# A spiking step and a mixture of experts on one core: four kinds of TensorE and VectorE steps change their place in the program order

**Trace summary.** How to read it: one execution, slowest core, us unless ns; L and a number is a source line. 1 busy time by engine, 2 the same in 40 slices (tenths; PEclk the granted TensorE clock), 3 DMA queues, 4 the chain that set the end, 5 groups by cost and what they waited for, 6 DMA issues and landing times.

```text
span 334.9 us, 6758 instructions
## 1 busy us (share of the span) xinstructions
PE 306.2 (91%) x1948; PEld 277.5 (83%) x1948; DVE 218.1 (65%) x512; ACT 172.7 (52%) x303; POOL 156.5 (47%) x180
## 2 busy tenths in 40 slices
PE   0599999989998799879999899999999989999995
PEld 0488888868886699879999899999999868888884
DVE  4888879789878998459744344544431197866662
ACT  5759863973667475835555465756555211212020
POOL 3401115878864047546777777777777200000000
PEclk9999999997999999979999999999999999999999
DMA  6899665467996335433676565555322489847011
GB/s 188 166 360 205 170 140 162 134 203 162 307 185 206 98 95 143 146 112 120 169 221 208 181 216 176 171 177 173 135 104 110 135 297 339 284 154 219 2 63 63
DMA packets 36353, 57.79 MB, mean 173 GB/s; under 512 B 7520, under 2 KB 22880, under 8 KB 36320
## 3 DMA queue, kind: packets, MB, share of 16 engines
q1 hardware_dynamic: 27056, 30.03, 30.4%
q0 software_dynamic: 9264, 27.34, 27.3%
HBM read 33.15 MB, written 24.20 MB: 171 GB/s over the span
## 4 chain that ended last, share of the span: by engine, by line
PE 70%; DVE 12%; issue 6%; DMA 5%; POOL 3%; ACT 3%; SPq 1%; DVEq 0%; POOLq 0%; ACTq 0%
PE ps_d L1244 14%; PE ps L1217 12%; PE ps L1219 12%; PE ps L1218 12%; POOL x_slots L434 2%; PE ps L1411 2%; PE ps_d L1411 2%; PE ps L1370 2%; PE ps_t L1217 1%; DVE front L777 1%; PE ps_d L1370 1%; PE ps_r L1219 1%; DVE x L783 1%; PE ps_t L1219 1%; PE ps_r L1217 1%
## 5 line engine op out<-in xcount | busy, mean ns | idle before, releaser
L434 POOL DMA_INDIRECT x_slots<-base,slot_i x64 | 68.0, 1063 | 40.8 <-issue 22.8
L1217 PE MATMUL ps<-w_hi,parts 128*128 x192 | 58.7, 306 | 3.7 <-DVE parts L1156 1.3
L1244 PE MATMUL ps_d<-w_down,works 128*128 128x256 f32 x240 | 56.3, 386 | 1.6 <-DVE works L1133 1.6
L1219 PE MATMUL ps<-w_lo,parts 128*128 x192 | 54.7, 285 | 0.0
L1218 PE MATMUL ps<-w_hi,parts 128*128 x192 | 54.4, 283 | 0.0
L1217 PE MATMUL ps<-x_hi,w_hi 128*128 128x512 f32 x128 | 54.0, 422 | 0.0
L1244 PEld LDWEIGHTS ps_d<-w_down,works 128*128 128x128 f32 x240 | 46.3, 195 | 8.8 <-DVE works L1133 2.0
L580 ACT ACTIVATE works<-ps 128x512 f32<-128x512 f32 x32 | 19.0, 594 | 65.9 <-PE ps L1219 64.2
L1219 PE MATMUL ps<-x_lo,w_hi 128*128 128x512 f32 x128 | 51.2, 400 | 0.0
L1218 PE MATMUL ps<-x_hi,w_lo 128*128 128x512 f32 x128 | 51.0, 398 | 0.0
L449 POOL DMA_INDIRECT y_rows<-front,y_row x40 | 39.2, 981 | 12.2 <-issue 10.4
(11 more groups left out here) (156 smaller groups left out, 645.8 us busy)
## 6 DMA issues: line engine op xcount, KB each, us to landing
xg<-x_slots SPq DMA_DIRECT2D x72, 129.0 KB
w_lo<-w_all POOLq DMA_DIRECT2D x9, 512.0 KB, 6.5
front<-y_rows SPq DMA_DIRECT2D x9, 512.0 KB, 5.5
x<-x_t SPq DMA_DIRECT2D x16, 256.0 KB, 5.1
xg<-w_all POOLq DMA_DIRECT2D x8, 512.0 KB, 7.7
out<-base SPq DMA_DIRECT2D x16, 256.0 KB, 2.8
xg<-y_rows SPq DMA_DIRECT2D x7, 512.0 KB, 4.7
x_slots<-zeros SPq DMA_DIRECT2D x1, 1024.0 KB, 8.7
```

The lines of the kernel that those rows point to most:

```text
L434: nc.gpsimd.indirect_dma_start(x_slots, bass.IndirectOffsetOnAxis(ap=slot_i[:, k, r * RT + t:r * RT + t + 1], axis=0), base[:, rows_at(g) ...
L1217: nc.tensor.matmul(out, x_hi, w_hi, start=start, stop=False, skip_group_check=True)
L1219: return nc.tensor.matmul(out, x_hi, w_lo, start=False, stop=stop, skip_group_check=True)
L1244: last = nc.tensor.matmul(ps_d[t // 2][:, (t % 2) * C:(t % 2 + 1) * C], hid_of(g, b)[:, t * P:(t + 1) * P], w_down[:, b * C:(b + 1) * C], ...
```

**Starting point.**

- time, median of 3 (lowest, highest): 338.25 us (337.38, 339.94)
- the profiled execution: its time: 337.02 us
- its span, first to last instruction: 334.9 us
- PE busy: 306.2 us, 91% of the span
- DVE, ACT, POOL busy: 218.1, 172.7, 156.5 us
- mean granted TensorE clock: 0.99 of 2.4 GHz
- groups 0 to 3 end, first expert step: 104.4 us
- last expert product down: 258.0 us

**Computes.**

```
# layer 0: integrate and fire
rates  = relu(x) * 0.001
c      = cond[:, None, :] + cumsum(rates, axis=1)
fl     = floor(c)
x      = x + (fl - previous fl) / 0.001
# layer 1: shared expert and 8 routed experts, two for each token
shared = silu(xf @ w1) * (xf @ w3) @ w2             # 256 -> 512 -> 256
s      = sigmoid(concat(xf, cond) @ router_W)       # 8 scores
top 2 of s + router_bias; gates = their s / their sum
h      = gelu(xf @ W1e[e]);  y = h @ W2e[e]         # 256 -> 256 -> 256
x      = x + (shared + sum of gate * y) / 3
```

**Patch.**

- `ranks(1)` stood between the two halves of `up(2, 3)`, and stands after both now. `ranks(2)` moves from the end of expert step 1 to the end of step 2, `ranks(3)` from the end of step 8 to step 9, between the products up and the transposes of line 1411.
- Step 1's transposes go to the bank `ps[3]` instead of `ps_d[0]`, so the wait for `finish(3)` (`s_base`), which frees `ps_d`, stands ahead of step 3's transposes instead of step 1's.
- `to_rows(2, 1)` moves behind `down(1, 1)`, and its `copy_rows(2, 1)` on ACT behind `split(2)`.
- The first late unit stands at (4, 7) instead of (4, 3); of groups 4, 5, 6 and 7, which had 4, 5, 4 and 3 units, each has 1, 5, 5 and 5 now, and unit 15 is the last, at (7, 7).

```diff
-        ps_x, ps_h = [ps[0], ps_d[0]], [ps[2], ps_d[1]]
+        ps_x = [ps[0], ps[3]] + [ps[0], ps_d[0]] * (STEPS // 2 - 1)
+        ps_h = [ps[2], ps_d[1]]
...
# ACT, beside(1, at)
-                    elif at == 6:
-                        copy_rows(2, 1)
                     elif at == 7:
                         split(2)
+                        copy_rows(2, 1)
                         copy_rows(3, 0)
...
# ACT line 700, DVE line 1156, PE line 1370: ps_x[s % 2] becomes ps_x[s]
...
# DVE, fill_late
-                n = {(4, 3): 0, (4, 4): 1, (4, 5): 2, (4, 7): 3, (5, 1): 4, (5, 3): 5, (5, 4): 6, (5, 5): 7,
-                     (5, 7): 8, (6, 1): 9, (6, 3): 10, (6, 5): 11, (6, 7): 12, (7, 1): 13, (7, 3): 14,
-                     (7, 5): 15}.get((g, at))
+                n = {(4, 7): 0, (5, 1): 1, (5, 3): 2, (5, 4): 3, (5, 5): 4, (5, 7): 5, (6, 1): 6, (6, 3): 7,
+                     (6, 4): 8, (6, 5): 9, (6, 7): 10, (7, 1): 11, (7, 3): 12, (7, 4): 13, (7, 5): 14,
+                     (7, 7): 15}.get((g, at))
...
# PE, shared(g)
-                if g == 2:
-                    up(2, 3, (0,))
-                    ranks(1)
-                    up(2, 3, (1,))
-                else:
-                    up(g, 3)
+                up(g, 3)
                 if g == 0:
                     to_rows(1, 0)
-                elif g == 1:
-                    to_rows(2, 1)
+                elif g == 2:
+                    ranks(1)
                 elif g == 3:
                     to_rows(5, 1)
                 down(g, 1)
                 if g == 0:
                     to_rows(1, 1)
+                elif g == 1:
+                    to_rows(2, 1)
                 down(g, 2)
...
# PE, experts_beside(s), at the end of step s
-                if s == 1:
+                if s == 2:
                     ranks(2)
...
-                elif s == 8:
-                    ranks(3)
...
# PE, experts()
-                    if s == 1:
+                    if s == 3:
                         pe.wait_ge(s_base, 2 * NS)
...
                     if s == 6:
                         to_rows(7, 1)
+                    elif s == 9:
+                        ranks(3)
                     if 2 <= s <= STEPS + 1:
```

More of the change, by code:

```diff
@@ L700, in experts @@
                         after(act_e, s_eup, s - 1)
-                        nc.scalar.activation(xt_hi[s % 2].rearrange("p c s -> p (c s)"), ps_x[s % 2][:, :],
+                        nc.scalar.activation(xt_hi[s % 2].rearrange("p c s -> p (c s)"), ps_x[s][:, :],
                                              ACT.Copy).then_inc(s_exhi, 1)
@@ L1155, in experts @@
                         after(dve, s_eup, s - 1)
-                        nc.vector.tensor_tensor(xt_lo[s % 2].rearrange("p c s -> p (c s)"), ps_x[s % 2][:, :],
+                        nc.vector.tensor_tensor(xt_lo[s % 2].rearrange("p c s -> p (c s)"), ps_x[s][:, :],
                                                 xt_hi[s % 2].rearrange("p c s -> p (c s)").bitcast(F32),
@@ L1369, in to_channels @@
                     for c in range(CC):
-                        last = nc.tensor.transpose(ps_x[s % 2][:, c * 2 * P + u * P:c * 2 * P + (u + 1) * P],
+                        last = nc.tensor.transpose(ps_x[s][:, c * 2 * P + u * P:c * 2 * P + (u + 1) * P],
                                                    xg[:, s % XR, u, c * P:(c + 1) * P], ident)
```

**After the run.** Faster: a run takes 0.84% less time than it did.

| | before | after |
|---|---|---|
| median of 20 executions of each | 336.58 us | 334.02 us |
| lowest, highest | 335.0, 340.94 | 331.71, 336.98 |
| the profiled execution: time, span | 337.02, 334.9 | 335.45, 333.4 |
| its mean granted clock, of 2.4 GHz | 0.990 | 0.994 |

The ratio is 0.9916 (95%: 0.9892 to 0.9939): by it the change takes 2.8 us off (the two medians differ by 2.6), not 7.1. The time of 334.0 lies in the range, but near its upper end, and the size of the gain belongs to the case "within 1%", which had a chance of 0.11. Twenty executions also put the kernel before 1.7 us lower than the three that the prediction started from.

The account below looks back on a forecast made before the run. PE, busy 91% of the span, bounds the kernel, so only its waits and low-clock time can be regained. Terms of 1.7 + 0 + 0 + 3.5 + 1.9 = 7.1 us from 338.25 give 331.2 us; range 329.4 to 334.9.

Parts of the forecast that it names:

- within 1%: Whole kernel: the measured time differs from before by no more than about 1%, 3.4 us; chance 0.11.
- Group 2: ranks(1) behind both halves of up(2, 3): no PE wait, downs at the full clock, 3.1 us gained.
- the sum: All terms over the whole kernel: 1.7 + 0 + 0 + 3.5 + 1.9 = 7.1 us gained.
- Group 3: PE must wait 1.4 us at to_rows(4, 1) for ACT, held by weights 8; 1.7 of 3.1 us remain.
- rival B: ACT's queue takes all of group 2's gain: weights 8 land 1.7 us later; 332.9 us, chance 0.10.
- rival A: Low clock moves, behind group 3's new wait or ranks(2), instead of going; price 1.6 us, 332.8 us, chance 0.14.
- Where the low clock falls: On PE, the clock fell only behind waits of 1.3 and 2.1 us that ranks products followed.
- First expert steps: Step 1's bank and ranks(2): DVE has no gap, so PE's waits move later; 0 us, bounds -0.3 and +1.5.
- rows of group 2: Moving to_rows(2, 1) and its copies, which didn't wait: 0 us, at most 0.4 either way.
- `ranks(3)`: Moved into step 9: PE's 2.1 us wait shrinks to 0.27, 3.5 us gained; PE's wait at step 20 stays 0.7.
- Late units: Unit 0 at (4, 7), behind block 3's product on DVE: no wait ahead of down(4, 3), 1.9 us gained.

Follow-up runs that it names:

- ACT's new order: The changed kernel with split_w(8) placed behind silu(3, 0) and copy_rows(4, 0) in ACT's program: 330.1 us, ratio 0.9807; timed again, 329.9 us, 0.9770.

**Why the prediction was right, and where it failed.**

**Group 2: right.** No wait, `ranks(1)` at 74.05, the downs at 74.74 and at the full clock.

**The number was right, the sum was not.** The sum had 7.1 us and 2.8 were measured. The time fell into the range because the kernel before is faster than its three first executions said.

**Group 3: the step that failed.** The term of 1.7 us came out as a loss of 2.1, below its lower bound of nothing. The prediction wrote: "I take the ACT row as it stands, since nothing ahead of these loads in POOL's order is changed." POOL's order is indeed unchanged, and the issue moved by no more than the noise. But a load's landing is not set by its queue alone. With `ranks(1)` in its old place weights 8 took 7.0 to 7.5 us in six profiled executions; with it moved, 8.4 to 10.4 us in five, and 7.75 and 7.87 in the two that also held the load of x. The prediction had this as rival B, at the right size (1.7 us), with the right neighbour for about half of it in one pair of profiles, and a chance of 0.10. It had the low clock behind the new wait as rival A, with 0.14. It priced them apart, and they came together. That the one feeds the other is likely, not shown: with a wait of 3.1 to 3.3 us in group 3 came 1.2 GHz, with 2.2, 1.5 and 0.5 it did not. One profiled execution of each kernel is what that rests on. That both come had no place in its list. Counted from 57 us on, group 3's end is 2.1 us later than before where it should have been 1.7 sooner: 3.8 us, of which 1.8 are the later landing, 1.7 the low clock. Some 0.2 is the subtraction itself: 89.29 is the chain's time for `to_rows(4, 1)`, while PE's timeline, whose clock ACT's row goes by, starts it at 89.13.

That this term was the miss, and not the gain of group 2, is shown by ACT's new order: with the landing taken off PE's path, the kernel gains 6.5 and 7.8 us in two measurements. That is about the 7.1 of the sum, but not a proof of each term, since this order also takes away the wait of 1.4 us that the sum had left in: 8.5 would be its full worth.

**Where the low clock falls: wrong.** The prediction read four waits and concluded that it fell only where `ranks` follow the wait. It fell with plain waits of 3.1 to 3.3 us in group 3, and behind about 2 at step 20 in two kernels (1.96 and 2.11; not in three others with 2.2 to 2.3 there), and behind `ranks(1)`'s 1.35 it stayed away in two of the seven executions that have it. Behind `ranks(3)`'s 2.1 it came in all five. So `ranks` are not needed for it, and a wait of a given length does not decide it. The Trainium skill (TensorE: Matmul & The Clock Gate, "A second HAM failure mode: psum-queue depth-cycling") tells of a kernel in which short idle times between groups of products, frequent enough, made the clock swing, and names no product that must follow. These traces agree in that one point; how frequent the idle times must be, no run here shows.

**First expert steps, rows of group 2: right.** 12.42 us before and 12.43 after from `finish(3)` to the first product down of step 3, and no difference in the pair of kernels with and without them.

**`ranks(3)`: right in the mechanism and in size.** 3.4 us in the ledger, 3.2 timed alone, for 3.5. The clause "PE's wait there stays 0.7, since both sides move alike" was too tight. From the last rows of route 3 to PE's step 20 the kernel before took 7.84 us, the shortest of the 13 profiled executions in which PE waited there; after took 9.53, the others 8.08 to 9.63. The profiled execution of before was a lucky one in this, and the prediction read a single draw as the value. That is why 1.6 us are missing in the ledger of two profiles, but not in the times: 3.2 us were gained with a wait of 1.96. How much of the 1.6 us is chance and how much the denser traffic stays open: there are long ones with `ranks(3)` moved (9.56) and without (9.63), and short ones with it (8.08) and without (8.30).

**Late units: right.** 1.9 us timed alone, and 1.9 in the profiles (`down(4, 2)` and `down(4, 3)` take 3.62 us in one go, before 5.52 with the wait), for 1.9.

**The rest of the 1.8 us of weights 8 stays open.** With the load of x held, weights 8 took 7.75 and 7.87 us, still 0.3 to 0.9 more than with `ranks(1)` in its old place, and in ACT's new order without the hold the same load took up to 10.4 us. What else of the moved program meets it wasn't found.

**What to carry to other kernels.**

When one engine is made early, look at what the next engine's queue has standing ahead of the work that it will be asked for: an in-order queue with a wait for a transfer in it makes the transfer's spread the bound, and not its time in one profile. Put the work that has its inputs ahead of the wait that doesn't; here the move of that one line turned 2.8 us into 6.5 to 7.8. And where one rival makes another likelier (a late landing, and a clock that falls behind waits), give the case of both a place and a price of its own.

**What the runs showed of the hardware.**

- The low clock varies between executions of one kernel. The executions of before that were timed beside the experiments had mean clocks from 0.982 to 1.0; the five at 0.999 or 1.0 took 334.3 to 336.8 us, the five at 0.985 took 339.3 to 342.8. One stretch of about 3.4 us at 1.2 instead of 2.4 GHz lowers the mean by 0.005 of the span and costs 1.7 us (worked out from its length: 3.4 x 0.5, over 335). The executions of the changed kernel at 0.995 took 333.0 to 334.3 us, two at 1.0 took 331.7 and 331.9, so the change gains about 3 us when neither kernel meets the low clock (335.1, the median of the five, to 331.8; from different sets); with ACT's new order all 12 were at 0.995 or above.
- One transfer of weights, issued by the same queue behind the same work, took 7.0 to 10.4 us. Where SyncE's load of x began 1.6 to 2.1 us behind it, it took 7.0 to 7.4 (five profiles, `ranks(1)` in its old place); where that load began 1.3 us behind it, 8.4 to 10.4 (five, `ranks(1)` moved), and 7.75 and 7.87 where it was held back. The rest isn't explained.
- The last scattered rows and the tile load that depends on them took 7.84 to 9.63 us from the scatter's start to PE's.
